# A diffusion block on one core: tables loaded in two waves, first scores from a part of the stacks, and another written-out order of steps

## The chip, the cores and the metric

One core of a Trainium2 chip runs the kernel. The metric is the device time of one execution in microseconds. TensorE does the matrix products, VectorE (DVE) and ScalarE (ACT) read and empty its accumulation banks, GpSimd (POOL) does small elementwise work, and DMAs are issued from the queue of SyncE (SP) and, at the start, from that of ScalarE.

## The reference

Input x is 4 samples of 512 tokens by 128 features, with a context of 77 tokens per sample and one condition vector. Four layers follow one another. The parts that cost time are these:

```python
x = _L0_xcond_ref(...)   # norm + adaLN, self-attention with RoPE and a 512x512 mask, cross-attention, MLP
x = _L1_xcond_ref(...)   # attention over the context, router, 3 experts, gate
x = _L2_xcond_ref(...)   # cross-attention
x = _L3_xcond_ref(...)   # norm + modulation, self-attention, cross-attention, MLP

def _attn(q, k, v, mask):                       # 16 heads of 8 features
    s = einsum('bqhd,bkhd->bhqk', q, k) / sqrt(8)
    s = where(mask, s, finfo.min)
    a = softmax(s)
    return einsum('bhqk,bkhd->bqhd', a, v)
```

With 16 heads of 8 features the self-attentions have large score tiles (512 x 512 for each head) from very short products.

## The kernel before

**Lanes and steps.** Each of the four samples is a lane (0 to 3). `sequence(s)` lists the lane's steps, and `tables()` lists the steps that prepare weights for all of them (written as steps of sample 1: `mods`, `mask_q`, `mask_t`, `mask_swap`, `bias_rows`, `anchors_`, `e2_t`, `e2_out`). A step such as `("max", a, hg, p)` names attention a (0 and 3 are self-attentions, 1, 2 and 4 are cross-attentions), a group hg of four heads, and a tile p.

**An order written out by hand.** The string `MERGE` has one letter for each of the 1827 steps. Letters a to d take the next step of lanes 0 to 3, e the next of the tables, and the others the next step of the maxima rows, `max`, `exp` or `pv` list of a lane. The result is `PLAN`. Each engine works through its own steps of `PLAN` strictly in that order, and waits on semaphores where a step needs another engine's result. So whatever stands behind a waiting step on an engine waits as well.

**A planner beside it.** The class `Order` walks through `MERGE` with estimated durations (`HOLDS`, `LANDED`). From them it chooses only which of 7 accumulation banks a step writes (a `max` or an `exp` takes two neighbouring ones), what it must wait for to do so, and where filler matmuls (`FILL`, line 1726) keep TensorE going. `MAX_PAIRS` and `EXP_PAIRS` (both 2) let a `max` or `exp` start in that estimate only when the one two before it is done. They put no wait into the program.

**A self-attention.** Queries and keys are projected and rotated (`rope`, lines 1519 on TensorE and 1300 to 1303 on DVE), split into three bf16 parts (`part1`, `parts`, line 1312), written to DRAM (`part1_out`, `parts_out`) and read back as stacks (`stack`, arguments: attention, 0 for queries or 1 for keys, part). Query stacks come in two halves, key stacks in four quarters, one for each hg. `max` (TensorE line 1558, DVE line 1329 in attention 0) finds the row maxima. After the 8 tiles of one hg, `max_parts` (POOL), `max_t` and `max_rows` carry the maxima into a further row of the query stack. Only then can `exp` (TensorE lines 1585 and 1590, ACT line 1084) and `pv` (line 1615) of that hg run.

**The start.** A first block loads tables and writes constants, and ends in a barrier of all engines. DVE waits there for the table `early` (all weights needed before the first cross-attention, 1119.5 KB). The second block begins with `load`, whose DMAs for `cx` and `cmask` stand on SP's queue behind all that the first block issued there, the 2432 KB table `late` last. On DVE, `ctx_stats` of lane 0 (line 1231) waits for them.

## Time and profile before

| | us |
|---|---|
| runs | 819.72, 823.75, 817.08; median 819.72 |
| profiled execution, its own time | 820.57 |
| span of the trace of that execution | 818.8 |
| busy in the span: TensorE / DVE / ACT / POOL | 764.2 / 635.3 / 515.2 / 201.9 |

The span runs from the first to the last instruction, and the profiled execution has 1.8 us around it. Busy time is the sum over instructions without overlaps. TensorE's matmuls are pipelined, so a share of 93% doesn't say that no time is left in them.

### The profile page before, as it was taken

Reading aid. Unit: us, or ns where it says so; the run is one execution under the profiler, and the core shown is the slowest. Engines: PE = TensorE matmul, PEld = TensorE weight load, DVE = VectorE, ACT = ScalarE, POOL = GpSimd, SP = SyncE. Lnnn points to the kernel's source line nnn. Section 1 sums busy time; section 2 is a strip of 40 time slices with the busy share of each in tenths; the row PEclk is TensorE's granted clock in tenths of the full one; section 3 lists DMA queues with packets and bytes.
Section 4 is the critical chain, followed back from the end, with each engine's and each line's share of the span. In section 5 each row is a group of like instructions: output and inputs, shape, how many; then the busy total and the mean of one; then the engine's idle time right before and its main releaser. Section 6 shows DMA issues by size and latency. Waiting matters only on the chain.

```text
span 818.8 us, 16364 instructions
## 1 busy us (share of the span) xinstructions
PE 764.2 (93%) x5816; PEld 329.6 (40%) x5816; DVE 635.3 (78%) x1687; ACT 515.2 (63%) x671; POOL 201.9 (25%) x464
## 2 busy tenths in 40 slices
PE   7787999999999998999999999999989999999897
PEld 7464223422323233445555644522423332323343
DVE  6589899999999856653346477998989998985652
ACT  0103465666676777885547463678776868887773
POOL 1031004012021222213062545233233121113310
PEclk8776799999999999999999999999999999999999
DMA  9273023223113413000030335053043231212301
GB/s 325 90 189 86 8 67 99 39 75 89 35 60 96 93 24 80 5 9 1 1 78 9 78 107 134 3 133 99 20 117 91 64 88 25 79 45 70 81 16 40
DMA packets 69604, 58.24 MB, mean 71 GB/s; under 512 B 23479, under 2 KB 66563, under 8 KB 69252
## 3 DMA queue, kind: packets, MB, share of 16 engines
q1 hardware_dynamic: 68200, 55.27, 25.6%
q10 hardware_dynamic: 1324, 1.92, 0.7%
q8 instruction: 48, 0.79, 0.4%
q14 instruction: 32, 0.26, 0.1%
HBM read 31.17 MB, written 24.49 MB: 68 GB/s over the span
## 4 chain that ended last, share of the span: by engine, by line
PE 63%; DVE 19%; issue 4%; ACT 4%; DMA 3%; POOL 3%; SPq 1%; DVEq 0%; POOLq 0%; ACTq 0%
PE pv_bank L1615 15%; DVE bank L1329 6%; PE bank L1558 6%; DVE mx L1332 4%; PE bank L1713 4%; PE bank L1585 3%; PE bank L1595 3%; PE bank L1708 3%; PE bank L1674 3%; ACT pr L1084 3%; PE bank L1675 2%; PE bank L1694 2%; PE bank L1590 2%; PE bank L1527 2%; DMA cmask<-mask_BxS_bf 2%
## 5 line engine op out<-in xcount | busy, mean ns | idle before, releaser
L1084 ACT ACTIVATE pr<-bank 128x1024 f32<-128x1024 f32 (+1 forms) x352 | 345.9, 1022 | 79.9 <-PE bank L1590 52.4
L1329 DVE CUSTOM_DVE_ANT_0 bank<-bank,mask_q 128x512 f32<-128x512 f32 x256 | 169.2, 719 | 7.0 <-PE bank L1558 6.5
L1332 DVE TENSOR_REDUCE mx<-bank 128x2 f32<-128x1024 f32 x128 | 152.2, 1218 | 10.8 <-PE bank L1558 9.7
L1615 PE MATMUL pv_bank<-pr,va 128*32 128x512 f32 x1024 | 136.7, 611 | 0.4 <-ACT pr L1084 0.3
L1558 PE MATMUL bank<-ks,qs 49*128 49x512 bf16 x512 | 96.9, 393 | 10.3 <-DVE mx L1329 4.9
L1334 DVE TENSOR_REDUCE mx<-bank 128x8 f32<-128x616 f32 x96 | 74.2, 794 | 27.2 <-PE bank L1564 26.7
L967 POOL CAST mp<-mx 128x16 bf16<-128x16 f32 x80 | 16.0, 200 | 297.1 <-DVE mx L1329 118.8
L1558 PEld LDWEIGHTS bank<-ks,qs 49*128 49x128 bf16 x512 | 24.1, 94 | 114.2 <-issue 40.9
L956 POOL TENSOR_TENSOR rstd<-var,eps_pow 128x4 f32<-128x4 f32 x32 | 32.8, 1026 | 123.0 <-DVE var L1276 121.3
L1585 PE MATMUL bank<-qs,ks 52*64 52x512 bf16 x512 | 53.0, 404 | 4.4 <-DVE mx L1329 2.0
L1595 PE MATMUL bank<-qs,ks 52*128 52x512 bf16 x256 | 47.8, 384 | 4.0 <-DVE mx L1332 3.0
L1615 PE MATMUL pv_bank<-pr,vac 128*32 128x512 f32 x384 | 50.5, 604 | 0.4 <-ACT pr L1084 0.4
L1590 PE MATMUL bank<-mask_k,identb 64*64 64x512 bf16 x256 | 50.9, 386 | 0.0
L1590 PE MATMUL bank<-mask_s,identb 64*64 64x512 bf16 x256 | 49.9, 386 | 0.0
L1088 ACT ACTIVATE u<-pv_bank 128x512 f32<-128x512 f32 x40 | 23.9, 597 | 39.3 <-PE pv_bank L1615 39.2
L1357 DVE TENSOR_TENSOR x<-x,bank 128x512 f32<-128x512 f32 x28 | 19.2, 685 | 34.6 <-PE bank L1719 19.9
L1119 ACT ACTIVATE hid<-bank,anchors 128x512 f32<-128x512 f32 x24 | 16.5, 687 | 44.5 <-PE bank L1675 44.5
L1284 DVE TENSOR_SCALAR xn<-x,mv,rstd 128x128 f32<-128x128 f32 x128 | 39.1, 374 | 6.6 <-POOL rstd L956 6.6
L1597 PE MATMUL bank<-qs,ksc 52*77 52x512 bf16 x192 | 35.6, 397 | 5.9 <-ACT pr L1084 2.2
L975 POOL CAST xn<-hid 128x512 bf16<-128x512 f32 x20 | 12.3, 613 | 110.3 <-DVE hid L1317 81.3
L1615 PEld LDWEIGHTS pv_bank<-pr,va 128*32 128x32 f32 x1024 | 20.9, 108 | 41.8 <-issue 28.8
L1329 DVE DVE_READ_ACCUMULATOR2_ANT mx<- 128x1 f32 x256 | 35.5, 139 | 0.0
(221 smaller groups left out, 1247.1 us busy)
## 6 DMA issues: line engine op xcount, KB each, us to landing
qs<-q_parts SPq DMA_DIRECT2D x80, 192.0 KB, 4.0
q_parts<-xn SPq DMA_DIRECT2D x20, 384.0 KB, 2.6
ks<-k_parts SPq DMA_DIRECT2D x64, 96.0 KB, 2.3
q_parts<-xn SPq DMA_DIRECT2D x20, 256.0 KB, 2.2
k_parts<-u SPq DMA_DIRECT2D x8, 384.0 KB, 2.4
q_parts<-u SPq DMA_DIRECT2D x20, 128.0 KB, 2.1
qs<-mrow SPq DMA_DIRECT2D x160, 6.0 KB
late<-late_w SPq DMA_DIRECT2D x1, 2432.0 KB, 18.3
```

The lines of the kernel that those rows point to most:

```text
L956: pool.tensor_tensor(rstd[s][:, :], var[s][:, :], eps_pow[:, 0:1].to_broadcast([P, TB]), ALU.pow).then_inc(pool_done, 1)
L1084: act.activation(pr[0:K, at:at + 2, :], pair(k)[0:K, :, :], ACT.Exp, scale=SCALE).then_inc(act_done, 1)
L1284: ins = dve.tensor_scalar(xn[s][:, t, :], x[s][:, t, :], mv[s][:, t, 0:1], rstd[s][:, t:t + 1], ALU.subtract, ALU.mult)
L1329: ins = dve.tensor_tensor_reduce(b[:, e, :], b[:, e, :], mask_q[:, qb, :], 1.0, -3e38, ALU.add, ALU.max, dst[:, e, g, qb:qb + 1])
L1332: dve.tensor_reduce(dst[:, :, g, qb], b[:, :, :], AX.X, ALU.max).then_inc(dve_done, 1)
L1334: dve.tensor_reduce(dst[:, :, :, 2 * p:2 * p + 2], b[:, :, 0:4 * NK].rearrange("p e (g t n) -> p e g t n", g=2, t=2), AX.X, ALU.max).then_ ...
L1558: ins = pe.matmul(b[:, e, :], qs[s][r:r + MROW, g, qb * P:(qb + 1) * P], ks[s][r:r + MROW, g, :], start=True, stop=True)
L1585: pe.matmul(b[HALF * c:HALF * (c + 1), e, :], ks[s][r:r + ROWS, g, kb * P + HALF * c:kb * P + HALF * (c + 1)], qs[s][r:r + ROWS, g, :], st ...
L1590: ins = pe.matmul(b[HALF * c:HALF * (c + 1), e, :], identb[r:r + HALF, r:r + HALF], m[r:r + HALF, kb, :], start=False, stop=True)
L1595: ins = pe.matmul(b[:, e, :], ks[s][r:r + ROWS, g, kb * P:(kb + 1) * P], qs[s][r:r + ROWS, g, :], start=True, stop=True)
L1597: ins = pe.matmul(b[0:NK, e, :], ksc[s][r:r + ROWS, g, :], qs[s][r:r + ROWS, g, :], start=True, stop=True)
L1615: ins = pe.matmul(b[32 * j:32 * j + 32, :], w, pr[:, n + j, :], start=(hg % 2 == 0 and kb == 0), stop=(hg % 2 == 1 and kb == last), skip_g ...
```

## The change

**Loads.** `early` is cut into `early` (575 columns of 4 bytes on 128 partitions, 288 KB: columns, biases, identity, router weights, `w_qkv0`) and `rest` (1664 columns, 832 KB). The first block now issues only x of lane 0 and `early` on SP, and on ACT the condition, `setup_a` (576 KB), the two RoPE tables and four small rows. ACT's activation stands ahead of those four. All else moves into the second block. SP's part becomes steps in the order: `fetch 0` (`rest`), `fetch 1` (`setup_o`, `setup_e`, two rows), `fetch 2` (`late`), and `load` of lanes 1 to 3 brings their x. ACT issues `setup_m` (640 KB), the mask (256 KB) and 14 small rows at the head of its second block.

**Clearing.** The memsets of `va` and of the four `vac` leave DVE. POOL does `va` in the first block and each `vac` in a step `clear` of the second. Each is one memset of 1152 columns and two of 192. ACT's `ctx_v` waits for it.

**Waits added.** `gates` (DVE), `bias_rows`, `ctx_k` and `ctx_v` (TensorE) wait for `rest`. They are steps behind the head of the kernel.

**Order.** `ctx_stats` and the conditioning of lane 0 come after its keys, and the first maxima need only `stack 0,0,0` and `stack 0,1,0`. `MAX_PAIRS` and `EXP_PAIRS` become 99, so the planner is limited by banks alone. `MERGE` is written anew (1834 letters), and `WARM_FIRST` goes from 24 to 10 matmuls. Read off the two strings, without times (each step with its sample first):

```
SP before:   0load 2load 0part1_out 0parts_out(0) 1load 0parts_out(1) 0stack(0,0,0) 0stack(0,0,1) 0stack(0,1,0) mask_swap 0stack(0,1,1) ...
SP after:    2load 0load 1load fetch0 fetch1 0part1_out 3load 0parts_out(0) 0parts_out(1) 0stack(0,0,0) 0stack(0,1,0) 0stack(0,1,1)
             mask_swap fetch2 0stack(0,0,1) 2part1_out 0stack(0,1,2) 2parts_out(0) 2parts_out(1) 2stack(0,0,0) 0stack(0,1,3) 0max_rows(0,0)
DVE before:  0ln_stats 2ln_stats mods0 0ln_norm mods1 0ctx_stats 0rope(0,0) 2ln_norm 0rope(0,1) mask_q 0parts(0) 0rope(1,0) 0rope(1,1)
             mask_t x3 0parts(1) 2ctx_stats 2rope x2 mask_t bias_rows 1ln_stats 2parts(0) anchors e2_t0 2rope e2_t1 2rope e2_out0 1ln_norm e2_out1 0max(0,0,0)
DVE after:   2ln_stats 0ln_stats mods0 0ln_norm mods1 2ln_norm 0rope(0,0) mask_q 0rope(0,1) 0rope(1,0) 0rope(1,1) 0parts(0) mask_t 0parts(1)
             mask_t 1ln_stats 2rope mask_t x2 2rope x3 1ln_norm bias_rows 2parts(0) 3ln_stats 2parts(1) anchors e2_t0 e2_t1 0max(0,0,0)
PE before:   mods0 mods1 0ln_t 0rope x2 2ln_t 0rope x2 mask_t x3 2rope x2 mask_t bias_rows anchors e2_t0 2rope e2_t1 2rope e2_out0 e2_out1 0max(0,0,0)
PE after:    mods0 mods1 0ln_t 0rope x3 2ln_t 0rope mask_t x2 2rope mask_t x2 2rope x3 bias_rows anchors e2_t0 e2_t1 0max(0,0,0)
POOL after:  0ln_rstd clear0 2ln_rstd clear1 0parts(0) 0parts(1) 1ln_rstd clear2 clear3 2parts(0) 2parts(1) 0max_parts(0,0)
Before exp(0,0,0) on TensorE: 42 steps before, 38 after; after it 0ctx_t, 0ctx_k, 0ctx_v and 0gates come later than it.
TensorE, whole kernel: 1289 steps in both; neighbours of another kind 1112 before, 1101 after; switches between the planner's modes
(max and exp, pv, exp of attention 0, all else) 791 and 784. Counting max and exp steps alone: runs of three or more max 24 before, 37 after.
```

```diff
-EARLY_W = (("cols", 32), ("mod_b", NMOD), ("e_b2", E), ("ident", P), ("w_rt", 3 * E), ("w_qkv0", 3 * D),
-           ("w_o0", D), ("w_co", D), ("w_p2", D), ("w_pr3", D), ("w_cp3", D), ("w_ck", D), ("w_k1", D),
+EARLY_W = (("cols", 32), ("mod_b", NMOD), ("e_b2", E), ("ident", P), ("w_rt", 3 * E), ("w_qkv0", 3 * D))
+REST_W = (("w_o0", D), ("w_co", D), ("w_p2", D), ("w_pr3", D), ("w_cp3", D), ("w_ck", D), ("w_k1", D),
            ("w_cv", D), ("w_v1", D), ("w_kv2", 2 * D), ("w_kvc3", 2 * D))
...
-        q, k = (of(s, ("rope", w, 0), ("rope", w, 1)) for w in range(2))
-        steps = (of(s, ("load",)) + norm(s, n) + of(s, ("ctx_stats",))
-                 + using("hidden", q + split(s, a, 0) + k + split(s, a, 1) + stack_queries(s, a)))
-        return steps + ([] if s == 0 else conditioning(s)) + keys_and_values(s, a)
+        steps = (of(s, ("load",)) + norm(s, n)
+                 + using("hidden", of(s, ("rope", 0, 0), ("rope", 0, 1), ("rope", 1, 0), ("rope", 1, 1)) + split(s, a, 0) + split(s, a, 1)))
+        if s:
+            return steps + stack_queries(s, a) + of(s, ("ctx_stats",)) + conditioning(s) + keys_and_values(s, a)
+        return (steps + of(s, ("stack", a, 0, 0)) + stack_keys(s, a, 0) + core(s, a) + stack_keys(s, a, 1) + of(s, ("stack", a, 0, 1))
+                + stack_keys(s, a, 2) + stack_keys(s, a, 3) + values(s, a) + of(s, ("ctx_stats",)))
...
-    return of(1, ("mods", 0), ("mods", 1), ("mask_q",), *[("mask_t", kb) for kb in range(TB)], ("mask_swap",), ("bias_rows",), ("anchors_",),
+    return of(1, ("fetch", 0), ("mods", 0), ("clear", 0), ("fetch", 1), ("mods", 1), ("clear", 1), ("mask_q",), *[("mask_t", kb) for kb in range(TB)], ("mask_swap",),
+              ("clear", 2), ("clear", 3), ("fetch", 2), ("bias_rows",), ("anchors_",),
...
-BANKS, MAX_PAIRS, EXP_PAIRS, PV_BANKS = 7, 2, 2, 1
+BANKS, MAX_PAIRS, EXP_PAIRS, PV_BANKS = 7, 99, 99, 1
...
-WARM, WARM_FIRST = .22, 24
+WARM, WARM_FIRST = .22, 10
...
             @block.gpsimd
+                link(pool, pool_link, n, pool.memset(va[0][:, :, :, :, :], 0.0))
...
-                do(dve.memset(va[0][:, :, :, :, :], 0.0))
-                for par in range(2):
-                    dve.memset(va[0][:, :, :, :, 32 * par + 8:32 * par + 16], 1.0)
-                for s in range(B):
-                    do(dve.memset(vac[s][:, :, :, :, :], 0.0))
-                    for par in range(2):
-                        dve.memset(vac[s][0:NK, :, :, :, 32 * par + 8:32 * par + 16], 1.0)
...
                 def load(k, s):
-                    if s >= LANES:
-                        sp.wait_ge(stored[s - LANES], 16)
+                    if s:
                         sp.dma_start(x[s][:, :, :], ...).then_inc(x_in[s], 16)
...
+                def fetch(k, s, n):
+                    if n == 0:
+                        sp.dma_start(rest_w[:, :], io["rest_w"]).then_inc(loaded_rest, 16)
+                    elif n == 1:
+                        sp.dma_start(scratch[:, sm:sw], io["setup_o"]).then_inc(loaded_setup, 16)
+                        sp.dma_start(scratch_e[:, 0:se], io["setup_e"]).then_inc(loaded_setup, 16)
...
+                    else:
+                        sp.dma_start(late[:, :], io["late_w"]).then_inc(loaded_late, 16)
...
+                def clear(k, s, o):
+                    link(pool, pool_link, n, pool.memset(vac[o][:, :, :, :, :], 0.0))
+                    for par in range(2):
+                        ins = pool.memset(vac[o][0:NK, :, :, :, 32 * par + 8:32 * par + 16], 1.0)
+                    ins.then_inc(pool_done, 1)
```

## Rows read from the trace of the kernel before

**Rows 1.** The page: busy time by engine, and granted TensorE clock in 40 slices.

```profile
PE 764.2 (93%) x5816; PEld 329.6 (40%) x5816; DVE 635.3 (78%) x1687; ACT 515.2 (63%) x671; POOL 201.9 (25%) x464
PEclk8776799999999999999999999999999999999999
```

**Rows 2.** Windows: stretch, its length, busy time by engine, granted clock, DMA share, GB/s.

```profile
5.00:10.00 5.00, 3.78 (x32) 3.58 (x30) 4.12 (x9) 0.13 (x1) 0.00 (x0) 1.00 1.00 397
...
82.00:88.00 6.00, 5.94 (x37) 1.42 (x33) 4.27 (x13) 2.56 (x5) 0.83 (x4) 0.50 0.14 24
...
100.00:140.00 40.00, 37.35 (x345) 10.26 (x343) 39.40 (x126) 25.21 (x27) 8.14 (x16) 1.00 0.23 62
...
220.00:260.00 40.00, 39.21 (x374) 11.40 (x372) 38.59 (x126) 27.18 (x31) 7.01 (x17) 1.00 0.23 64
...
sum 560.00, PE 528.49 PEld 227.17 DVE 402.77 ACT 389.21 POOL 156.44; mean PE 18.87 PEld 8.11 DVE 14.38 ACT 13.90 POOL 5.59
```

**Rows 3.** Timeline of the first block: start, duration, instruction, idle time ahead of it.

```profile
1.23 0.50 SPq L757 DMA_DIRECT2D early<-early_w  x1
...
3.69 0.67 ACTq L775 DMA_DIRECT2D ks<-c_rows  x1
...
9.87 1.28 ACT L783 ACT_TABLE_LOAD   x1 [9.87 <-issue]
...
10.26 0.42 DVE L813 COPY pr<-early 128x128 f32<-128x128 f32 x3
...
11.34 0.22 DVE L822 COPY w_rot<-early 128x128 f32<-128x128 f32 x1
```

**Rows 4.** DMA issues of the first 40 us: KB, and microseconds to landing.

```profile
late<-late_w SPq DMA_DIRECT2D x1, 2432.0 KB, 18.3
early<-early_w SPq DMA_DIRECT2D x1, 1119.5 KB, 7.6
...
cond<-cond_t ACTq DMA_DIRECT2D x1, 2.0 KB, 2.4
```

**Rows 5.** Timeline of the second block up to lane 0's rotation.

```profile
12.26 0.87 DVE L1271 BATCH_NORM_STATS2 stats<-x 128x6 f32<-128x128 f32 x4 [0.70 <-PEq L825]
...
12.41 8.24 PE L1429 MATMUL bank<-cond,pr 128*128 128x4 f32 x38 [3.63 <-PEq L825]
...
22.47 2.07 PE L1519 MATMUL bank<-xt,early 128*128 128x512 f32 x2 [0.87 <-ACT xt L1055]
...
27.78 0.29 DVE L1231 BATCH_NORM_STATS2 cstats<-cx 77x6 f32<-77x128 f32 x1 [6.07 <-DMA cmask<-mask_BxS_bf]
...
30.04 0.69 DVE L1300 TENSOR_TENSOR hid<-bank,cos 128x512 f32<-128x512 f32 x1
```

**Rows 6.** Timeline on the way to the first maximum.

```profile
36.37 1.08 PE L1519 MATMUL bank<-xt,early 128*128 128x512 f32 x2
...
52.64 1.81 PE L1472 MATMUL bank<-pr,qs 128*128 128x128 f32 x12
...
54.38 1.06 PE L1558 MATMUL bank<-ks,qs 49*128 49x512 bf16 x6
...
56.18 0.69 DVE L1329 CUSTOM_DVE_ANT_0 bank<-bank,mask_q 128x512 f32<-128x512 f32 x1
```

**Rows 7.** The chain that ended last, its longest DMA piece before 60 us.

```profile
12.55 15.20 DMA cmask<-mask_BxS_bf
```

**Rows 8.** Timelines: POOL and DVE instructions that run beside one another.

```profile
41.64 1.16 POOL L976 TENSOR_TENSOR u<-hid,u 128x512 bf16<-128x512 f32 x1
41.85 1.00 DVE L1237 TENSOR_SCALAR cmaskf<-cmask 128x77 f32<-128x77 uint8 x1
```

**Rows 9.** One source line: durations in ns, least, median and most.

```profile
L1284 DVE TENSOR_SCALAR xn<-x,mv,rstd x128: 328/340/1315, 18.2 to 802.6; 128x128 f32<-128x128 f32 x128
```

**Rows 10.** Waits over the whole span: total us, times, longest.

```profile
PEld bank L1558 <- issue: 40.9, 75, 1.7
PEld bank L1558 <- DVE mx L1329: 26.0, 35, 2.5
```

More of the change, by code:

```diff
@@ L85 @@
 STEPS = {
-    "mods": ("pe", "dve"), "mask_q": ("dve",), "mask_swap": ("sp",),
+    "mods": ("pe", "dve"), "mask_q": ("dve",), "mask_swap": ("sp",), "fetch": ("sp",), "clear": ("pool",),
     "mask_t": ("pe", "dve"), "bias_rows": ("pe", "dve"), "anchors_": ("pe", "dve"), "e2_t": ("pe", "dve"), "e2_out": ("pe", "dve"),
@@ L344, in before @@
         if kind == "gate_cols":
-            return [("dve", (1, "mods", rest[0]))], []
+            return [("dve", (1, "mods", rest[0])), ("sp", (1, "fetch", 0))], []
         if kind == "load":
@@ L350, in before @@
         if kind == "proj":
-            return [me("act", "ln_t", QKIN_LN[rest[0]]), ("sp", "late")], []
+            return [me("act", "ln_t", QKIN_LN[rest[0]]), ("sp", (1, "fetch", 2))], []
         if kind == "ctx_norm":
@@ L355, in before @@
             return [me("sp", "ctx_out")] + ([me("pe", "exp", {1: 1, 2: 2}[rest[0]], HG - 1, 1)] if rest[0] else []), []
+        if kind in ("ctx_k", "ctx_v"):
+            return [me("act", "ctx_t"), ("sp", (1, "fetch", 0))], [("pool", (1, "clear", s))] if kind == "ctx_v" else []
         if kind == "v":
@@ L384, in before @@
         simple = {"e2_out": ("dve", "e2_t", 0 if rest == (0,) else 1),
[L385 removed]
+                  "gates": ("dve", "gate_cols", *rest),
                   "ctx_split": ("dve", "ctx_k"), "ctx_out": ("dve", "ctx_split"),
@@ L608, in column @@
                 at += n
-        early = sb("early", [P, columns(EARLY_W)]); late = sb("late", [P, columns(LATE_W)])
+        early = sb("early", [P, columns(EARLY_W)]); rest_w = sb("rest", [P, columns(REST_W)]); late = sb("late", [P, columns(LATE_W)])
         def w(name):
-            for held, table in ((early, EARLY_W), (late, LATE_W)):
+            for held, table in ((early, EARLY_W), (rest_w, REST_W), (late, LATE_W)):
                 if name in [other for other, _ in table]:
@@ L757, in _ @@
                 sp.dma_start(early[:, :], io["early_w"]).then_inc(loaded, 16)
-                for s in range(1, LANES):
-                    x_load(s)
-                sp.dma_start(scratch[:, sm:sw], io["setup_o"]).then_inc(loaded_setup, 16)
-                sp.dma_start(scratch_e[:, 0:se], io["setup_e"]).then_inc(loaded_setup, 16)
-                sp.dma_start(rows[0:1, :, :], io["bias_rows"].rearrange("(a r) d -> a r d", a=1)).then_inc(loaded_setup, 16)
-                sp.dma_start(rt_row[0:1, :], io["L1_xcond_router_b"].rearrange("(a e) -> a e", a=1)).then_inc(loaded_setup, 16)
-                sp.dma_start(late[:, :], io["late_w"]).then_inc(loaded_late, 16)
             @block.scalar
@@ L1028, in ctx_v @@
                 def ctx_v(k, s):
+                    act.wait_ge(pool_done, count("pool", (1, "clear", s)))
                     act.wait_ge(pe_done, count("pe", k))
```

91 lines of the change are left out of this document (50 added, 41 removed).

## Prediction

> **What bounds the kernel now.** I began with the page [rows 1]: TensorE is busy for 93% of the span, but its clock digit is low in the first five slices, which are the first 100 us. So the head of the kernel and the rest have to be read apart. The windows [rows 2] do that. From 100 us on the clock is full, and TensorE and DVE are busy together: 37.35 and 39.40 of 40 us in the first window, 39.21 and 38.59 in the last of the first self-attention. There the maxima on DVE set the pace with TensorE close behind. From 260 us on TensorE is busy for 528.5 of 560 us (the window ends 1.2 us behind the span), so 30 us of idle time are all that an order could win there.
>
> The head is different, and its timeline has two stalls in it. First, the second block starts at 12.2 us. Ahead of it stand DVE's work on `early`, from 10.26, when its memsets end, to 11.56, and ACT's table load at 9.87, behind 24 DMA issues [rows 3]. `early` itself had landed at about 8.8 (issued at 1.23 [rows 3], and 7.6 us to landing [rows 4]). Second, TensorE has the first rotation of lane 0 done at 24.5, yet DVE reads it at 30.04, since `ctx_stats` stands ahead of it on DVE and waits until 27.78 for a mask of 10 KB [rows 5]. That mask's DMA takes 15.2 us [rows 7] because it lies on SP's queue behind `late`, which lands 18.3 us after its issue at 9.1 [rows 4], at 27.4. From 32 us to 54 us the chain is mostly TensorE's own list: rotations, mask transposes, biases, anchors. The first maximum is multiplied at 54.38 and read at 56.18 [rows 6].
>
> The Trainium skill, page "DMA: Bandwidth & Descriptors", section "Issuing engines are not separate DMA queues", says that DMAs of all issuing engines share 16 engines and interleave. By that, moving loads from one queue to the other brings nothing and only their order counts. It agrees with the trace's mask behind `late`, and the sum below needs nothing of it.
>
> **Part by part.** The sum runs along the chain to the first maximum, and then asks how much of that survives.
>
> *First block.* ACT now issues 4 DMAs until about 2.6 us, has the condition at 0.73 + 2.4 = 3.1 [rows 4], loads its table (1.28), computes (0.2), and issues four rows (1.5 in all, from the 0.67 of the first and three smaller ones [rows 3]): about 6.1. DVE needs `early`. Ahead of it and beside it 256 + 288 + 576 + 256 KB move instead of 4 MB. The old first block moved 397 KB a microsecond from 5 to 10 us [rows 2], and these 1376 KB take 3.5 us behind a first byte at about 2: it lands at about 5.5. The work on it takes 1.3 us (10.26 to 11.56 [rows 3]): 6.9. The old barrier took 0.65. So the block ends at 7.5 instead of 12.2: 4.7 us gained. POOL's memset of `va` is not in the trace. Its nearest rows are 1.16 us for 512 columns with two inputs [rows 8], which makes 4.5 us for 2048 columns, and DVE's own 1.9 us; both end under 6.9, so it is covered. Bounds of the gain: 3 (slow loads) and 5.7 (loads hidden).
>
> *Statistics and modulation.* DVE now starts with lane 2, whose x is issued only in the second block: an added wait, and lane 0's statistics stand behind it though its x is there. x lands 2.4 to 5 us after its issue, so lane 0 has its statistics at 12 to 14.5, `mods 0` and the normalization at 15.5 to 18. Meanwhile TensorE works on `mods 0` and `mods 1`, 8.24 us for 38 matmuls [rows 5]. `setup_m`, 640 KB in the second block beside x of two lanes, lands at about 12.8, 1.3 us after `mods 0` ends on TensorE. So `mods 1` ends at 17.1, `ln_t` and its copy at 18.9, and the first rotation begins at 19.0 instead of 22.47. The added wait of DVE is hidden by `mods 1`; with a late x it costs up to 1 us.
>
> *From the rotation to the first maximum.* `ctx_stats` is gone from here, so nothing waits for the context. TensorE's list of this stretch is the same without `e2_out`. I added its pieces from the timeline at the durations of before: eight rotations, from 2.07 down to 1.08 and less [rows 5, 6], together 13.2; transposes 0.7; mask 1.7; biases 2.6; anchors 6.8 in two pieces overlapping to 6.2; `e2_t` 1.75: 26.1. DVE's list is 20.5 us, so TensorE is the later one. 19.0 + 26.1 + 1.5 for gaps between engines makes 46.6 for the first maximum on DVE, against 56.18: 9.6 us earlier, of which 4.7 are the first block and 4.9 the wait for the mask. If the denser list gets the full clock (rotations at 1.08 instead of 2.07 [rows 5, 6]) DVE's list is the bound, at 41 to 42, and 14 us are gained.
>
> *What was only moved.* In the stretch that follows DVE is the bound, and it now has to do there what was done earlier: `ctx_stats` of two lanes (27.78 to 30.01, 2.2 each) and two copies of `e2_out` (1.1), less the statistics of lane 3 (1.5) that came forward: 4.0 us given back. `e2_out` on TensorE (1.8 [rows 6]) goes with it. Against that DVE idles 5.5 of the 40 us after 60 us, mostly where TensorE runs at half clock, as in 82 to 88 us with 4.27 of 6 [rows 2]. The new order puts the first `exp` ahead of the context's products, so I let 2 of these fill up. Net: 2 us given back (bounds 0 and 4).
>
> *Queues passed.* `fetch 2`, 2432 KB, stands on SP ahead of the second half of the query stack and of the third quarter of the keys. At 397 KB a microsecond [rows 2] it holds them for 6 us. They are needed 16 maxima of 1.3 us later, so it is covered. `late` is first read behind 230 us. `rest` and `setup_o` are issued at about 9 to 12.5 us and land before 20; `bias_rows` comes at about 35. The clears of `vac` are needed by `ctx_v` alone. The costs of these waits are zero while that holds; if the loads ran at half speed they still would.
>
> *Clears on POOL.* Four clears of 1536 columns, by the same two bounds as above 1.5 to 3.5 us each. They stand ahead of lane 2's `ln_rstd`, whose normalization precedes lane 0's rotation on DVE; its result is there at 17.5 to 18.5, and the rotation is at 20: covered with 1.5 us to spare. Beside POOL, some DVE instructions take much longer than alone: 1.00 us for `cmaskf` while a POOL instruction runs to 42.80 [rows 8], and a normalization tile 1315 ns where the median is 340 [rows 9]. The clears run beside two normalizations, `mods` and the mask conversion. Price if each waits for its clear: 1 to 3 us. I take 0.5, since a memset reads nothing and most of DVE's instructions beside POOL's keep their usual length.
>
> The Trainium skill, page "SBUF — State Buffer", section "Who interferes with whom", has this as a lock: a DVE instruction in a two-port mode and a GpSimd instruction exclude one another for their whole length. That speaks against moving memsets to POOL. By it the sum would be 2 to 3 us worse.
>
> *The rest of the order.* From 260 us on the steps are the same in slightly different places, the end of the kernel the same too. 7 fewer switches of mode, at the 0.55 us that a weight load stands idle for "issue" on average (40.9 in 75 [rows 10]), are worth 3.8 us at most; waits of TensorE for maxima (26.0 in 35 [rows 10]) can go either way by as much. I take 1.5 us of gain, bounds 5 of gain and 8 of loss.
>
> **Sum**, against the profiled execution's own 820.6: 9.6 - 2 - 0.5 + 1.5 = 8.6 us of gain, 812.0; against the median of 819.7 it is 811.1. The full clock in the head would add up to 4 more; I take 1 of it, for the gap in TensorE's work at the mask's wait is gone. **Forecast 810.**
>
> **Rivals.** *(a) The head gains more:* full clock before the first maximum (14 instead of 9.6) and the idle 5.5 us of DVE filled, with the later order neutral or better: 820 - 18 = 802. For it: the stretches at half clock in the head [rows 1, 2]. Against: from 82 to 88 us TensorE was busy for 5.94 of 6 us and had half clock all the same [rows 2].
>
> *(b) Moved, not removed:* DVE and TensorE are both over 96% busy until 260 us, so the 4 us given back count in full, the clears hold DVE up for 3, and the first block gains only 3. Then 7.9 - 4 - 3 and nothing from the order: 818.5 to 816. For it: [rows 8, 9]. Against it: the wait for the mask is on the chain and surely goes.
>
> *(c) Slower:* the new order queues three and more maxima in a row 37 times instead of 24. Seven banks hold three pairs, so from the fourth on TensorE stands in its own order until DVE has read one (1.3 us for two halves), and exponentials behind them leave ACT and then `pv` without work. 13 more such runs at one or two banks' waiting are 17 to 34 us. Above about 10 us it outweighs the head: 827. Against it: the longest runs (12 and 15) are shorter now (13 and 13), and `pv` and single steps stand between them.
>
> *(d) It doesn't do what it says:* x of lane 2 and `setup_m` land late (5 us more), and the first rotation is where it was. Only the mask's wait goes: 817.
>
> **How the numbers follow.** Runs of this kernel differ by 0.4% from their median, so about 1% (8 us, 811.5) is what can be told from no change. Chances: forecast 0.55 (805 to 814), (a) 0.16, (b) with (d) 0.19, (c) 0.10. The forecast's own range lies across 811.5; of its 0.55 I give 0.38 to faster and 0.17 to no change. So faster is 0.38 + 0.16 = 0.54, the same 0.17 + 0.19 = 0.36, slower 0.10. The range from 801 to 821 leaves out (c) and the end of (a).
>
> **What would show it.** Right: the second block begins near 7.5 us; no DMA of a mask on the chain; the first rotation on TensorE at 19 and on DVE at 20 to 21; the first maximum at 45 to 48; ACT's first exponential near 62 instead of 77; TensorE's busy time from 260 us on about as before. Wrong: `DMA x` or `setup_m` as releaser of the first statistics or of `mods 1` for more than 3 us; DVE instructions of 1 us beside POOL memsets; in 100 to 260 us more than 8 us idle on DVE; waits of TensorE for maxima well over 26 us.

## The result, and the profile after

The changed kernel takes **811.52 us** (median of four runs, 810.43 to 813.21). The kernel before takes 820.57 on the same chip. The ratio is 0.988 with a 95% interval of 0.984 to 0.992. The same kernel measured twice more (e6 and e12 below) gave 0.985 (0.979 to 0.991) and 0.988 (0.985 to 0.991), and all 14 of its executions lie between 808.9 and 815.0. All three intervals leave out 1. The profiled execution took 811.83 with a span of 810.0.

The page after, the two lines that answer to [rows 1]:

```profile
PE 758.8 (94%) x5766; PEld 324.3 (40%) x5766; DVE 631.0 (78%) x1672; ACT 513.5 (63%) x671; POOL 208.9 (26%) x479
...
PEclk9955999999999999999999999999999999999999
```

TensorE's busy time fell by 5.4 us. In this execution the low clock digits are in the third and fourth slice, and the first two are full. In e6 and e12 the same kernel's digits begin with 6757 and 7757, so where the low clock falls isn't a mark of the change.

The timeline after, for [rows 3], [rows 5] and [rows 6]: start, duration, instruction, idle time ahead of it.

```profile
0.72 1.38 POOL L781 MEMSET va<- 128x1536 f32 x1 [0.29 <-POOLq L1803]
6.79 0.50 DVE L801 COPY pr<-early 128x128 f32<-128x128 f32 x3 [5.66 <-DMA early<-early_w]
8.79 0.37 SPq L848 DMA_DIRECT2D x<-x  x1
8.99 3.97 PE L1443 MATMUL bank<-cond,pr 128*128 128x4 f32 x18 [3.31 <-PEq L813]
13.86 4.43 PE L1443 MATMUL bank<-cond,pr 128*128 128x4 f32 x20 [0.90 <-DMA pr<-setup_m]
14.21 0.87 DVE L1285 BATCH_NORM_STATS2 stats<-x 128x6 f32<-128x128 f32 x4 [6.05 <-DMA x<-x]
18.14 1.08 POOL L953 MEMSET vac<- 128x1152 f32 x1
18.23 1.69 DVE L1298 TENSOR_SCALAR xn<-x,mv,rstd 128x128 f32<-128x128 f32 x4
20.25 1.59 DVE L1183 COPY affine<-mod 128x4 f32<-128x4 f32 x1
20.77 1.05 POOL L953 MEMSET vac<- 128x1152 f32 x1
20.85 1.72 DVE L1298 TENSOR_SCALAR xn<-x,mv,rstd 128x128 f32<-128x128 f32 x4
21.96 2.08 PE L1536 MATMUL bank<-xt,early 128*128 128x512 f32 x2 [0.87 <-ACT xt L1068]
24.07 0.69 DVE L1314 TENSOR_TENSOR hid<-bank,cos 128x512 f32<-128x512 f32 x1 [1.50 <-PE bank L1536]
45.71 0.69 DVE L1343 CUSTOM_DVE_ANT_0 bank<-bank,mask_q 128x512 f32<-128x512 f32 x1
```

Three things are to be seen. The second block begins at 8.8 instead of 12.2. TensorE's first rotation nevertheless begins at 21.96, only 0.5 us earlier than before. But DVE now reads it at once, at 24.07 instead of 30.04, and the first maximum follows at 45.71 instead of 56.18: **10.5 us earlier**.

The chain of waits after, up to the first rotation (start, us, what), shows what took the first block's place:

```profile
8.79 5.40 DMA x<-x
...
17.18 1.03 POOL rstd L960
...
21.96 5.42 PE bank L1536 x6
```

No mask is on it. Behind 28.7 us this chain runs over DVE and POOL, up to the first maximum. The table `late` is issued at 42.1, and what it takes to land is 11.4 us instead of 18.3:

```profile
late<-late_w SPq DMA_DIRECT2D x1, 2432.0 KB, 11.4
```

To see how much of the head's gain arrives, I use the 40 copies `u<-pv_bank` of ACT, two for each attention of each lane. They are the same work in both kernels. Start before, and the differences to it in the profiled executions (sample, attention, half; the labels are those of the experiments below):

| copy | before | after | e6, e12 (same kernel) | e7 | e9 | e3 | e4 | e10 | e11 |
|---|---|---|---|---|---|---|---|---|---|
| 0, 0, 0 | 111.04 | -8.4 | -12.7, -12.3 | -12.7 | -12.3 | -4.8 | -10.1 | +0.1 | -3.9 |
| 3, 0, 1 | 299.23 | -6.8 | -10.7, -10.7 | -10.9 | -10.8 | -4.9 | -7.6 | +2.1 | -3.9 |
| 1, 3, 1 | 656.82 | -9.6 | -12.0, -12.0 | -14.8 | -14.7 | -3.1 | -6.4 | +2.1 | -4.2 |
| 3, 4, 1 | 791.63 | -8.5 | -11.0, -8.5 | -13.7 | -13.6 | -0.5 | +0.5 | +2.1 | -4.2 |

In the first profile after, the gain is 8.4 us at the first copy and 8.5 at the last. In e6 it goes from 12.7 to 11.0, and in e12 from 12.3 to 8.5. So everything is won in the head, and the other 700 us of new order give nothing in one profile and go with a loss of 1.7 and 3.8 us in the two others; e12 loses 2.9 of its 3.8 between two copies near 771 and 778 us of before, where its clock was low. The windows of the first profile say the same. After, the first 40 us behind 100 us, and 560 us to the end:

```profile
100.00:140.00 40.00, 37.69 (x356) 10.77 (x355) 39.30 (x124) 25.29 (x30) 8.12 (x19) 1.00 0.34 84
...
252.00:812.00 560.00, 526.68 (x3943) 229.12 (x3938) 405.89 (x932) 388.29 (x495) 155.46 (x366) 0.99 0.24 60
```

In the window moved by the gain, TensorE is busy for 526.7 us where it was 528.5 [rows 2]. Its waits at the maxima's matmuls after, for [rows 10] (total us, times, longest), are a little shorter for issue, and 28.3 us in two lines for maxima:

```profile
PEld bank L1575 <- issue: 37.8, 72, 1.8
...
PEld bank L1575 <- DVE mx L1343: 15.6, 24, 1.8
...
PEld bank L1575 <- DVE mx L1346: 12.7, 23, 0.9
```

Before has a second such line too, beside the 26.0 us of [rows 10], so that these waits fell from 37.8 to 28.3 us:

```profile
PEld bank L1558 <- DVE mx L1332: 11.8, 19, 1.5
```

At the exponentials' matmuls they rose. There they were 14.5 and 11.4 us before (L1595, L1585) and are 13.6 and 21.1 after (L1612, L1602). The four lines add up to 63.7 us before and 63.0 after.

### The profile page after: what moved, and what is told of

The parts are those of the page before. It is cut to its first block, busy times and chain, and to the rows that moved or that the text cites. A ratio compares the mean times of both kernels' runs of the same rounds, so it can differ in the third digit from the quotient of the medians.

```text
span 810.0 us, 16299 instructions
## 1 busy us (share of the span) xinstructions
PE 758.8 (94%) x5766; PEld 324.3 (40%) x5766; DVE 631.0 (78%) x1672; ACT 513.5 (63%) x671; POOL 208.9 (26%) x479
## 4 chain that ended last, share of the span: by engine, by line
PE 60%; DVE 27%; issue 5%; ACT 4%; POOL 2%; DMA 1%; SPq 0%; DVEq 0%; POOLq 0%; ACTq 0%
PE pv_bank L1632 14%; DVE bank L1343 10%; PE bank L1575 5%; DVE mx L1346 5%; PE bank L1730 4%; PE bank L1725 4%; ACT pr L1097 3%; PE bank L1612 3%; PE bank L1544 3%; PE bank L1602 3%; PE bank L1691 3%; PE bank L1692 2%; PE bank L1711 2%; DVE xn L1298 2%; PE bank L1614 2%
## 5 line engine op out<-in xcount | busy, mean ns | idle before, releaser
L1346 DVE TENSOR_REDUCE mx<-bank 128x2 f32<-128x1024 f32 x128 | 152.5, 1219 | 13.0 <-PE bank L1575 11.3
L1632 PE MATMUL pv_bank<-pr,va 128*32 128x512 f32 x1024 | 138.9, 617 | 0.3 <-ACT pr L1097 0.3
L1575 PE MATMUL bank<-ks,qs 49*128 49x512 bf16 x512 | 99.3, 400 | 9.1 <-DVE mx L1343 3.8
L1575 PEld LDWEIGHTS bank<-ks,qs 49*128 49x128 bf16 x512 | 24.2, 94 | 111.2 <-issue 37.8
L1602 PE MATMUL bank<-qs,ks 52*64 52x512 bf16 x512 | 53.1, 404 | 5.2 <-DVE mx L1343 3.0
L1101 ACT ACTIVATE u<-pv_bank 128x512 f32<-128x512 f32 x40 | 23.9, 598 | 46.5 <-PE pv_bank L1632 46.5
L1612 PE MATMUL bank<-qs,ks 52*128 52x512 bf16 x256 | 48.2, 385 | 5.1 <-DVE mx L1346 2.1
L1298 DVE TENSOR_SCALAR xn<-x,mv,rstd 128x128 f32<-128x128 f32 x128 | 44.1, 413 | 9.3 <-POOL rstd L960 9.2
L1068 ACT ACTIVATE xt<-bank,affine 128x512 f32<-128x512 f32 x32 | 24.9, 778 | 29.9 <-PE bank L1529 29.8
L979 POOL CAST xn<-hid 128x512 bf16<-128x512 f32 x20 | 12.2, 612 | 110.8 <-DVE hid L1331 82.7
## 6 DMA issues: line engine op xcount, KB each, us to landing
late<-late_w SPq DMA_DIRECT2D x1, 2432.0 KB, 11.4
```

Source lines behind the costliest of these rows:

```text
L1298: ins = dve.tensor_scalar(xn[s][:, t, :], x[s][:, t, :], mv[s][:, t, 0:1], rstd[s][:, t:t + 1], ALU.subtract, ALU.mult)
L1346: dve.tensor_reduce(dst[:, :, g, qb], b[:, :, :], AX.X, ALU.max).then_inc(dve_done, 1)
L1575: ins = pe.matmul(b[:, e, :], qs[s][r:r + MROW, g, qb * P:(qb + 1) * P], ks[s][r:r + MROW, g, :], start=True, stop=True)
L1602: pe.matmul(b[HALF * c:HALF * (c + 1), e, :], ks[s][r:r + ROWS, g, kb * P + HALF * c:kb * P + HALF * (c + 1)], qs[s][r:r + ROWS, g, :], st ...
L1612: ins = pe.matmul(b[:, e, :], ks[s][r:r + ROWS, g, kb * P:(kb + 1) * P], qs[s][r:r + ROWS, g, :], start=True, stop=True)
L1632: ins = pe.matmul(b[32 * j:32 * j + 32, :], w, pr[:, n + j, :], start=(hg % 2 == 0 and kb == 0), stop=(hg % 2 == 1 and kb == last), skip_g ...
```

## The experiments

"Before" is the kernel before on the same chip, and ratios are to it with 95% intervals. Line numbers shift by a few between kernels.

### e1, e2: the mask's wait and the first block, each alone in the kernel before

e1:

```
+for s in (0, 2):      # SP, first block, ahead of setup_o, setup_e and late
+    sp.dma_start(cx[s] ...); sp.dma_start(cmask[s] ...)
-# the same two of lanes 0 and 2 in load (second block)
```

> The kernel before, with one edit: the context and mask DMAs of lanes 0 and 2 stand ahead of setup_o, setup_e and late on SP's queue. My theory: the wait for the mask was a real stall on the chain; DVE reads the first rotation near 24 us instead of 30.0, the first maximum is read 5 to 6 us earlier (50.5 instead of 56.2), every later step too, and the time falls by 5 us (815.5). The deferral rival (b): both engines are full until 260 us, so most of it is swallowed and the time falls by 1 to 2 us at most.

Measured: ratio 0.9996 (0.9959 to 1.0032), first maximum 54.44 (before 56.18), first copy 2.1 us earlier. The wait went, but something else came. Timeline of e1:

```profile
10.88 3.35 SPq L765 DMA_DIRECT2D evt<-bias_rows  x1
...
15.72 0.87 DVE L1276 BATCH_NORM_STATS2 stats<-x 128x6 f32<-128x128 f32 x4 [4.16 <-PEq L828]
...
28.05 0.69 DVE L1305 TENSOR_TENSOR hid<-bank,cos 128x512 f32<-128x512 f32 x1 [0.74 <-PE bank L1524]
```

With four more small DMAs ahead of it SP was held for 3.35 us at one issue, which took 0.35 before, and the second block began at 15.7 instead of 12.2. It began 3.5 us late and the rotation was read only 2 us earlier. So my 24 us for that reading and 815.5 for the time were missed (821.1 came), e1 mixes two things, and by itself it doesn't price the wait.

e2:

```
-dve.memset(va ...); for s in range(B): dve.memset(vac[s] ...)   # first block
+pool.memset(...)                                                # the same, on POOL
-# ACT, first block: 14 small row DMAs ahead of the activation
+# ACT: activation early, the 14 rows at the head of the second block
```

> The kernel before with only the first block made shorter: the memsets of va and vac on POOL, ACT's activation ahead of fewer DMAs, 14 small rows issued in the second block. All loads stay as they were. My theory: the second block begins near 10.7 us instead of 12.2, but the wait for the mask ends when late has landed, so DVE's first rotation stays at 30 and the gain is 0 (within 0.5 us). Rival: the start of the second block and the mask's wait add up, and 1.5 us or more are gained.

Measured: ratio 0.9991 (0.9961 to 1.0022), first copy 1.4 us *later*. Timeline of e2:

```profile
11.12 0.87 DVE L1271 BATCH_NORM_STATS2 stats<-x 128x6 f32<-128x128 f32 x4 [0.67 <-PEq L819]
...
27.52 0.29 DVE L1231 BATCH_NORM_STATS2 cstats<-cx 77x6 f32<-77x128 f32 x1 [7.74 <-DMA cmask<-mask_BxS_bf]
...
29.78 0.69 DVE L1300 TENSOR_TENSOR hid<-bank,cos 128x512 f32<-128x512 f32 x1
```

The block is 1.1 us shorter, and DVE waits longer for the same mask: 7.74 us instead of 6.07 [rows 5]. It still reads the rotation at 29.78, so with the mask landing at 27.4 the shorter block gained nothing. Why the first maximum came later by 1.5 us (57.64) this run doesn't show.

### e5, e11: only the large table moved

```
-sp.dma_start(late ...)                      # first block
+if s == 2: sp.dma_start(late ...)           # in load, behind x, cx, cmask of lane 2
```

> The kernel before with one edit: late is issued in the second block, behind the context and mask DMAs of lanes 0 and 2. In the first experiment the four small DMAs held SP up, so that its second block began at 15.7 us; here nothing is put into the first block. My theory: the second block begins at 12, DVE reads the first rotation at 24 to 25 us (30.0 before), the first maximum at 51, and all later steps keep those 5 us: 817 to 818 against 822.8 on this chip. Rival (b), swallowed behind: first maximum at 51 but the steps from 110 us on only 1 to 2 us early.

> The kernel before with only the 2.4 MB transfer issued behind the loads of lanes 0 and 2, as once before (0.990 with 0.982 to 0.998 in four executions, in two groups at 812 and 820). If the move of that transfer brings the head's half of the gain (about 4 us, the first maximum 3.8 us earlier), the ratio is 0.993 to 0.997, 817 to 819. If it brings all of it, 0.987 to 0.990. If nothing, 0.999 to 1.001.

Measured: e5 0.990 (0.982 to 0.998), e11 **0.9925** (0.9895 to 0.9956). All 15 executions have a median of 816.9. In e11 the context's statistics run at 22.36, DVE reads the rotation at 24.62, and the first maximum begins at 50.21 (52.38 in e5). By its ratio, e11's moved line brings 6 us (4 to 9 by the interval), where the whole change brings 10 to 12. By the copies in the table it brings 3.9 to 4.2 us of 8.5 to 12.7. So it is roughly half of the gain. The ratio lies between the first two of e11's three cases. The profiled execution of e5 was the slowest of its four. There the 3.8 us won at the first maximum are 1.7 at the first copy, as its rival had it, while the median of 816.1 is on the side of the theory.

### e3: the loads of the change, the order of before

The changed kernel with the old `MERGE` (and the letters for the `fetch` and `clear` steps), the old `self_in`, the limits 2 and the old filler matmuls.

> The changed kernel (tables in two waves, fetch and clear steps, POOL's memsets) with the order of steps of before: 7 letters for the new steps are put into the old MERGE, and ctx_stats stands in the head again. My theory: the loads bring nearly all of the gain, since every step from 110 us on is 8 to 9 us early in the changed kernel and the order behind the head nets nothing; the time is 812 to 814, with the first maximum at 48 to 50 us and less given back behind it. Rival: moving ctx_stats and starting maxima with a part of the stacks is what gains; then this kernel is within 3 us of before.

Measured: 0.9940 (0.9918 to 0.9962), first maximum 53.04, first copy -4.8. I had expected 812 to 814 and the first maximum at 48 to 50, so the theory that the loads bring nearly all of it failed, and the rival (within 3 us of before) is not quite met either. Both this and e11 are near 0.993: splitting `early` and clearing on POOL bring nothing that can be seen beyond the move of `late` while the order is the old one. The chain of e3 says where the order's 7.3 us up to the first maximum (53.04 against 45.71) come from:

```profile
26.67 2.71 PE pv_bank L1742 x22
```

2.7 us are 22 filler matmuls that the planner had once put into the wait for the mask. The wait is gone and they stand on the chain, in e11 too (2.45 us). The new order has none, and 12 matmuls of `e2_out` (1.8 us [rows 6]) go behind the first maximum too. Another 0.9 is a rotation that begins later (22.89). The other 2 us of the 7.3 are not taken apart. The changed loads and the old order with the limits at 99 were not run, so how the gain beyond e3 divides between the order and the limits is known only through e4 and e10.

### e4, e10: the limits of the planner

e4 is the changed kernel, e10 the kernel before, each with this line of the other:

```
-BANKS, MAX_PAIRS, EXP_PAIRS, PV_BANKS = 7, 99, 99, 1
+BANKS, MAX_PAIRS, EXP_PAIRS, PV_BANKS = 7, 2, 2, 1      # e4; e10 the other way
```

> The changed kernel with MAX_PAIRS and EXP_PAIRS back at 2 and the same order of steps. 426 steps get other banks and 145 another thing to wait for. My theory: the order sets the time, and the banks given under one estimate are as good as under the other: 811.5 within 2 us. Rival: banks given with the right limit save waits, and this kernel is 3 us or more slower.

> The kernel before with its own loads and its own order of steps, and only the two limits on pairs of banks raised from 2 to 99, so that 231 steps get another bank and 56 wait for another step; the filler matmuls stay as they were. Theory from the run that took the limits away from the changed kernel (the order must be made under the limit that it runs with): here the order was made under a limit of 2, so other banks bring nothing or cost, 820 to 828, a ratio of 1.000 to 1.008. Rival (the limit itself is what costs): 813 to 818, a ratio of 0.992 to 0.997, with TensorE waiting less for maxima and the milestones behind 100 us ahead by a growing amount.

Measured: e4 **0.9979** (0.9953 to 1.0005), e10 1.0018 (0.9987 to 1.0049). The order of steps stays the same in both; e4 gets other banks for 426 steps and e10 for 231. So the limit taken alone is worth nothing, but the new order without it loses nearly all the gain. My theory for e4 failed, and its rival (3 us or more slower) came true with 8 to 10 us. Its column in the table keeps the head (-10.1) and loses it bit by bit on the way. The largest piece is 6.0 us between the copies at 623 and 688 us, where the changed kernel's own profiles lose 2.2 to 2.3 as well, so 3.7 of e4's loss lie there. The windows of e4 there (stretch, length, busy PE, PEld, DVE, ACT, POOL, clock, DMA share, GB/s):

```profile
652.00:654.00 2.00, 1.23 (x8) 0.67 (x8) 1.37 (x4) 2.00 (x4) 1.02 (x2) 1.00 0.00 0
654.00:656.00 2.00, 1.64 (x10) 0.69 (x9) 2.00 (x4) 1.54 (x2) 1.78 (x6) 0.87 0.19 74
656.00:658.00 2.00, 1.60 (x8) 0.50 (x8) 1.21 (x2) 1.44 (x3) 0.96 (x1) 0.50 0.90 328
658.00:660.00 2.00, 2.00 (x7) 1.20 (x8) 1.97 (x4) 1.01 (x2) 0.00 (x0) 0.50 0.00 0
660.00:662.00 2.00, 2.00 (x7) 0.32 (x5) 0.50 (x3) 0.98 (x2) 0.00 (x0) 0.50 0.00 0
```

TensorE stands for 0.77 us, then for 0.36, and then its clock is at the lower level (1.2 GHz) for some 6 us, with 7 matmuls in 2 us where there were 12 to 20 in the windows from 640 to 650. The changed kernel stands there for about as long, 0.74 and 0.34 us, and keeps its full clock:

```profile
648.00:650.00 2.00, 1.26 (x11) 0.41 (x9) 2.00 (x4) 1.69 (x4) 0.24 (x1) 1.00 0.00 0
...
652.00:654.00 2.00, 1.66 (x13) 0.78 (x12) 2.00 (x3) 2.00 (x3) 1.69 (x4) 1.00 0.62 236
```

e4's waits from 600 to 670 us have a line that is nearly empty in the changed kernel (0.2 us, once):

```profile
PE bank L1612 <- DVE mx L1346: 1.4, 3, 0.6
```

So other banks cost TensorE about a microsecond of waiting here. That the stretch at the lower clock came of it is not shown: the changed kernel has a standstill of the same size without it, and such stretches come and go between executions (below). Over the whole kernel the four wait lines for maxima add up to 66.5 us in e4 against 63.0, which is far less than the 8 to 10 us that the runs lost, so that most of the price of the old limits stays unexplained. In e10 the old order runs with other banks, and its 2.1 us in the table come mostly from one such wait between 250 and 285 us, which the kernel before doesn't have:

```profile
PE bank L1586 <- DVE mx L1330: 1.5, 1, 1.5
```

### e8: `late` in the second block, but ahead of its other loads

```
+if s == 2: sp.dma_start(late ...)            # ahead of x of lane 2
-sp.dma_start(late ...)                       # in fetch 2
```

> The changed kernel with late issued ahead of all loads of the second block, so that x of lanes 2 and 1, the contexts and rest stand behind its 2432 KB on SP's queue. My theory: what counts is what a queue carries first. x of lane 2 lands about 6 us later (20 instead of 14.2), DVE's first statistics with it, and the first maximum and all later steps come 5 to 6 us later: 817 to 818. Rival: the loads are spread over 16 engines and interleave, and x comes at most 2 us later.

Measured: 0.9931 (0.9896 to 0.9965). Lane 2's statistics start at 20.97 (after 14.21):

```profile
20.97 0.87 DVE L1285 BATCH_NORM_STATS2 stats<-x 128x6 f32<-128x128 f32 x4 [12.94 <-DMA x<-x]
...
30.82 0.69 DVE L1314 TENSOR_TENSOR hid<-bank,cos 128x512 f32<-128x512 f32 x1 [1.51 <-PE bank L1536]
```

The steps up to the first maximum (52.21) are 6.5 to 6.8 us later than after. This puts the cause in again with the rest of the change in place: whatever DVE needs first must not stand behind 2432 KB. Nor does another queue keep a load clear of it. `setup_m` is issued on ACT's queue and landed in 5.0 us after, and here, with `late` issued on SP's queue in the same microsecond, it takes 10.8:

```profile
pr<-setup_m ACTq DMA_DIRECT2D x1, 640.0 KB, 10.8
```

### e6, e12: the changed kernel again

> The changed kernel, unchanged, beside these runs, since its first result rests on four runs. If the gain stands it is 812 to 814 against 822 to 823 here, and every step from 110 us on is 7 to 10 us early. It also shows whether the dips of the granted clock behind 100 us (370, 590 us before; 590 us alone in the changed kernel) lie at fixed places or come and go between executions: if they come and go, they belong to neither kernel, and about 2 us of the difference between the two profiles is chance.

> The changed kernel unchanged, beside the variants on one chip: 810 to 813, a ratio of 0.985 to 0.990. Its first maximum begins between 44.5 and 46 us, and the time to the first copy of weighted values is 53 to 57 us, longer by as much as TensorE was granted half of its clock there (33 us at half clock in the one execution that took 57.0, 20 us in the one that took 53.5).

Measured: 810.37 (0.985) and 813.83 (0.988), so one came 1.6 us below its expectation and one 0.8 us above. The first maxima begin at 44.88 and 45.29, but the first copy comes 4 us earlier than in the first profile. The same window of the first profile after, then of e6:

```profile
70.00:80.00 10.00, 8.87 (x52) 2.21 (x50) 7.99 (x26) 4.29 (x7) 2.73 (x7) 0.67 0.00 1
```

```profile
70.00:80.00 10.00, 8.65 (x83) 3.32 (x84) 9.79 (x36) 5.09 (x9) 2.02 (x6) 1.00 0.01 3
```

One program, two executions: from 70 to 80 us 52 matmuls and 26 instructions on DVE in one, 83 and 36 in the other. From the first maximum to the first copy it took 57.0 us with a mean clock of 0.71, and 53.5 at 0.81 in e6 and 0.77 in e12. So a lower mean clock goes with a longer stretch, but e12 doesn't bear out that the length follows the time at half clock: with 0.77 instead of 0.81 it took the same 53.5 us.

### e7, e9: mending what the change left

e7 puts lane 0's statistics (its x is there) ahead of lane 2's, by the letters of `MERGE`, and leaves out the filler matmuls that the planner would put in then. e9 adds this:

```
+for o in range(2): pool.memset(vac[o] ..., 0.0)   # POOL, first block, behind va
 def clear(k, s, o):
-    pool.memset(vac[o] ..., 0.0)
+    if o >= 2: pool.memset(vac[o] ..., 0.0)
```

> The changed kernel with lane 0's ln_stats and ln_rstd ahead of lane 2's, whose x arrives at 14.2 us. The planner's filler matmuls are left out. My theory: the wait for x of lane 2 is the first piece of the chain; the normalization of lane 0 ends by 14 to 15 us, TensorE goes from mods 1 (18.3) straight into ln_t instead of at 19.97, the first rotation begins at 20.3 instead of 21.96, and the first maximum comes 1.5 us earlier: 1.5 us gained. Rival: TensorE's list to the first maximum is bound elsewhere (DVE's list), and less than 0.5 us is gained there.

> The changed kernel with lane 0's statistics ahead of lane 2's, and the two large clears of the context tables of lanes 0 and 1 taken out of the second block and put into the first, where GpSimd is idle from 2.7 us on. Theory (the clears slow VectorE's neighbours: with them the normalisation of lane 0 took 1.69 us and copies of four columns 1.3 to 1.6 us, without them 1.11 and 0.16): the two normalisations take 1.1 us each, VectorE reads the first rotation near 22 us (22.5 with the clears) and the first maximum begins near 42.5 to 43.5 (43.7 with the clears), the time 0.5 to 1.5 us less than with the clears, 809 to 811. Rival (the clears run beside work that waits anyway): the instructions get shorter, the first maximum stays at 43.7 within 0.3 and the time with it. Second rival: the rows are slow for another cause (GpSimd's own small steps, transfers landing in the same memory): they stay at 1.5 us or more without the clears.

Measured: e7 811.21, 0.984 (0.978 to 0.991), first maximum 43.68. e9 **809.89, 0.9822** (0.9783 to 0.9861), first maximum 43.32, with executions from 804.8 to 811.3; the changed kernel beside it took 811.8 to 815.0, and the two ranges don't overlap. Timeline of e9:

```profile
8.03 0.87 DVE L1289 BATCH_NORM_STATS2 stats<-x 128x6 f32<-128x128 f32 x4 [0.67 <-PEq L816]
13.50 0.87 DVE L1289 BATCH_NORM_STATS2 stats<-x 128x6 f32<-128x128 f32 x4 [3.98 <-DMA x<-x]
16.03 1.11 DVE L1302 TENSOR_SCALAR xn<-x,mv,rstd 128x128 f32<-128x128 f32 x4
...
18.56 1.11 DVE L1302 TENSOR_SCALAR xn<-x,mv,rstd 128x128 f32<-128x128 f32 x4
...
19.40 2.07 PE L1540 MATMUL bank<-xt,early 128*128 128x512 f32 x2 [0.87 <-ACT xt L1072]
21.51 0.69 DVE L1318 TENSOR_TENSOR hid<-bank,cos 128x512 f32<-128x512 f32 x1 [1.85 <-PE bank L1540]
```

Without the clears the normalizations take 1.11 us instead of 1.69 and 1.72, and DVE reads the rotation 2.6 us earlier than after. 2.4 of this remain at the first maximum. Of the 0.4 between e7 and e9 there, a block that began 0.5 earlier accounts for all, so e9's theory is right about the instructions and its first rival about the first maximum.

Behind it nothing of either is left. e7 is 1.2 us ahead of e6 at the first maximum and e9 2.0 us ahead of e12, but their first copies begin at 98.35 and 98.38, and at 98.73 and 98.77. The lead goes between 69 and 73 us. The same 8 matmuls and the same window, in e7 and then in e6:

```profile
69.12 1.93 PE L1633 MATMUL pv_bank<-pr,va 128*32 128x512 f32 x8
...
70.00:75.00 5.00, 3.98 (x34) 0.90 (x26) 4.00 (x14) 2.16 (x4) 0.82 (x4) 0.76 0.00 0
```

```profile
70.47 1.06 PE L1632 MATMUL pv_bank<-pr,va 128*32 128x512 f32 x8
...
70.00:75.00 5.00, 3.65 (x36) 1.07 (x36) 5.00 (x18) 2.91 (x6) 2.02 (x6) 1.00 0.00 0
```

e7 comes to them earlier and runs them at half the pace: its clock in this window is 0.76, and 0.73 in e9, while e6 and e12 have the full clock. Why it rose at about the same time and not at the same work is not shown. The times agree for e7: 811.21 beside 810.37 for e6 on the same chip, so the 1.5 us that I expected were not gained. For e9 they don't. Its median is 3.9 us below e12's, yet the two profiles run level up to 596 us, and e12 falls behind in two stretches, near 585 and 765 us, in which its clock was low. So no run shows that e9's gain comes of its edits in the head. Its chain shows the next owner of the head:

```profile
8.00 5.11 DMA pr<-setup_m
13.15 4.43 PE bank L1447 x20
```

## Why the prediction was right, and where it missed

The time was forecast at 810 and came at 811.5, the sum before the bonus for the clock at 811.1. That the waits in the head were what could be won held, but two steps missed in opposite directions, and that they cancelled to within 1 us is luck. The forecast had drawn its own line between faster and no change at 811.5, which is where the result fell. The interval of 0.984 to 0.992 puts it on the faster side.

**Bound.** Right. With the mask behind `late`, a shorter block is worth nothing (e2). Moving `late` alone brings about half (e5, e11), and putting it back ahead takes more than half away (e8: 0.9931 beside 0.985 for e6). The mask's wait was taken at 4.9 us. Between the start of the rotation on TensorE and its reading on DVE lay 7.57 us before and 2.11 after, so 5.5 were won.

**First block: the gain was put too large.** Its end was forecast at 7.5 and measured at 8.8 (8.0 to 8.9 in the other executions of this form), 3.4 us gained instead of 4.7. `early` landed at 6.8 instead of 5.5. The memset of `va` (1.38 us for 1536 columns, bounded at 4.5) was covered.

**Statistics and modulation: the step that failed.** I wrote that DVE's added wait for x of lane 2 is hidden by `mods 1` and costs up to 1 us, and put the first rotation at 19.0. It began at 21.96. x took 5.40 us to land, above my range of 2.4 to 5, and lane 0's statistics were done at 16.9 instead of 12 to 14.5. Behind that came the two normalizations, both lengthened by clears. e7 and e9 take this apart: with the statistics in the other order DVE reads the rotation 1.2 us earlier than in e6 (22.53 against 23.68), with the clears moved another 1.0 earlier, half of which is a block that began 0.5 earlier. e9's rotation stands at 19.40, near where I had put it. Of the 3 us, 1.3 are the late block and the other 1.7 this order and the clears. Rival (d), late loads, was thus half true: the first rotation stayed where it was.

**From the rotation to the first maximum: put too long.** Forecast 26.1 plus 1.5 us, measured 23.75 (23.2 in e12, 23.9 in e9). The gaps were sized well (TensorE is busy for 22.52 of the 23.75 us), the 26.1 were not. The list of before that I had added up ran its rotations at a mixed clock for 13.2 us; after they took 11.0, and 10.1 in e12. The rest is pieces that overlap, of which I had allowed for one. Nor is it TensorE alone that ends last there: from 28.7 us the chain after runs over DVE and over POOL's splitting of the queries and keys, for which DVE stands 1.6 us. This cancelled the 3 us above, so that 46.6 was forecast for the first maximum and 45.7 came. And I had not seen what e3 shows: 22 filler matmuls that would have been on the chain if the old order had stayed.

**Given back: mis-sized, and hit in one profile by luck.** Forecast 2 us. In the first profile 2.1 were given back (10.5 to 8.4), which looks like a hit, but e6 and e12 gave back nothing: they gained another 1.4. The mean clock in that stretch was 0.71 in the first profile, and 0.78 before, 0.81 in e6 and 0.77 in e12. DVE's busy time between the first maximum and the first copy rose only from 48.9 us to 49.8, 49.4 and 49.4, where I had added up 4.0 us of deferred work. So that work was mis-sized and mostly filled in, and a hit of 2.1 in one profile is luck. The low clock is the likelier reason for those 2.1 us, but e12 and before, nearly level in clock, differ by 1.4 us too, so that the clock alone doesn't explain the term. ACT's first exponential began at 66.2 (forecast 62, before 77.1).

**Queues passed.** Covered, as forecast, though both landings were later: `rest` had landed at 22.1 us instead of before 20, and `late` took 11.4 us instead of 6. From 44 to 100 us no engine waits for a DMA, in the first profile after and in e6.

**Clears.** Forecast 0.5 us. DVE and POOL do get in each other's way here (below). Between e7 and e9, with the block's start taken off, moving two clears is worth 0.5 us at the first rotation and nothing at the first maximum. So the size was about right at the rotation, and what the clears cost in the whole is not shown.

**The rest of the order.** Forecast 1.5 us of gain. Between the first and the last copy it was 0.1 in the first profile, and a loss of 1.7 in e6 and of 3.8 in e12, inside the bounds, with stretches at a low clock in it. Of the waits for maxima I had read one line of before (26.0 [rows 10]) and missed the second; together they fell from 37.8 to 28.3 us, but those of the exponentials rose by 8.8. So rival (c) is out, but only with the right banks. With the old limits it comes true by half: 10 us gained in the head and 10 lost later (e4). My row for it was a count of runs of maxima; the count was the same in e4, and the banks decided.

**Rivals (a) and (b).** (a) wanted 14 us at the first maximum. The most that the change gave there was 11.3 (e6), with 12.7 at the first copy, and one execution took 808.9. 802 was not reached. (b) is out: its first block gained 3.4 as it supposed, but what was moved did not count in full. It also took both engines for over 96% busy until 260 us, and TensorE was so for 93% (37.35 of 40 us) in the first window [rows 2].

What stays open: why the clock in the stretch from 60 to 90 us differs between executions, why a lead at the first maximum (e7, e9) is gone at the first copy, and by what path the old limits cost e4 its 10 us. No run changed anything to test the first two.

## What to carry to other kernels

A wait of an engine for a small transfer is a question of what was issued ahead of it: here one line moved behind four small loads brings 0.75%, while a first block made shorter on its own brings nothing. Large loads on another queue count too (e8). When such a wait is taken away, look next at what was put there to fill it (filler matmuls), and at which load becomes the last (x of another lane, then `setup_m`). An order written by hand and the assignment of banks belong together: the new order is worth its gain only with the new limits (e4), which bring nothing to the old one (e10). And an earlier first step is worth only what is left of it further on, so compare the milestones behind it before going on with the head.

## What the hardware showed that I had not expected

**A memset on POOL beside DVE.** It only writes, and still four tiles of normalization took 1.69 us for 1.11 beside it. The copy of 128x4 in the timeline after, which begins at 20.25 and takes 0.16 us in e9, ends at 21.84, and the five small instructions behind it end within 0.05 us of it; the memset ends at 21.82. This looks like the mutual exclusion that the Trainium skill, page "SBUF — State Buffer", section "Who interferes with whom", describes, and the traces agree in that one engine's instructions end with the other's, in the first profile and in e6 and e12. They don't show which came first: the memset begins 0.5 us behind that copy, while POOL is in its `ln_rstd` (19.81 to 20.81). That step and the transfers are not enough by themselves, for with both there and the memset gone the normalization takes 1.11 us (e9). In e9 a memset of 77x192 beside a normalization left it at 1.11.

**An issue can hold its engine up.** With four small DMAs more in e1 one issue of SP lasted 3.35 us instead of 0.35, and the second block began 3.5 us later. Before, one of 512 KB (`setup_o`) took 3.08. What holds such an issue is not shown.

**The clock is not the same in each execution.** Between two executions of one program the time at 1.2 GHz from the first maximum to the first copy, which is twice the length times one minus the mean clock, was 33 us and 20 us (25 us in e12), and the first copy came 4.3 us apart. Short dips behind 100 us come and go as well: in the changed kernel at 590 us in one execution, at 350, 580 and 590 in another, at 460, 580 and 760 in the third. A single profile can't tell 3 us of such a kernel.
